# A fifth gathered block, its h rows fetched plainly as f16 halves

## The edit

Five blocks are gathered instead of four, at main blocks 12, 20, 26, 32 and 40. h is stored to memory as its f16 halves, from `hl` instead of from `h_sb`. The indirect DMAs write those halves into a buffer of their own and add nothing. The edge features of a gathered block come through the same three buffers as those of main blocks (`RUNS` is the common order). TensorE sums them with f32 hots scaled by 4096, and the fetched rows with f16 hots, into one accumulator of 192 columns; VectorE joins the halves. The order within `load` is ids for all groups, then edges, with one value load for both. The first rows fetched go to places that h_sb does not occupy. The last three tiles of h are made by VectorE.

```diff
-GATHERED = 4
-ATTACHED = (14, 24, 34, 42)
+GATHERED = 5
+ATTACHED = (12, 20, 26, 32, 40)
-FETCH_EVERY = 25
-FETCH_PER = 3
+FETCH_ROWS = 12
+SOURCES_AT = (12, 20, 26)
+SCALAR_H = 46
-RES_ROWS = 5
+RES_ROWS = 8
-        h_dram = nc.dram_tensor("h_rows", [NT * P, C], F32).ap()
+        h_dram = nc.dram_tensor("h_rows", [NT * P, 2 * C], F16).ap()
...
+            def store_h(k):
+                t0, t1 = ROWS[k].start, ROWS[k].stop
+                sp.wait_ge(hl_ready, k + 1)
+                sp.dma_start(h_dram[t0 * P:t1 * P, :].rearrange("(t p) c -> p t c", p=P), hl[:, t0:t1, :]).then_inc(h_stored, 16)
...
+            store_h(0)
+            for s in range(TURN, NT):
+                sp.wait_ge(edges_done, s - TURN + 1)
+                load(s)
+                if s == TURN:
+                    load_sources(0)
+                    store_h(1)
+                if s == TURN + 1:
+                    load_sources(1)
...
             pool.wait_ge(h_stored, 32)
+            def gather_row(r):
+                j, at = r // (GROUPS * GT), r % (GROUPS * GT)
+                if j == 0:
+                    if at == GROUPS * GT - UNDER_H:
+                        pool.wait_ge(res_ready, 1)
+                    at = (at + UNDER_H) % (GROUPS * GT)
...
+                    if j == 1:
+                        pool.wait_ge(res_ready, len(RES))
+                    if j >= 2:
+                        pool.wait_ge(edges_done, runs_until(NM + j - 2))
+                nc.gpsimd.indirect_dma_start(
+                    out=gather_rows[k][:, g, t, :], out_offset=None, in_=h_dram,
+                    in_offset=bass.IndirectOffsetOnAxis(ap=gather_src[:, j, g, t:t + 1], axis=0)).then_inc(gather_done[k], 16)
-                        nc.gpsimd.indirect_dma_start(
-                            out=gathered[k][:, g, t, :], out_offset=None, in_=h_dram,
-                            in_offset=bass.IndirectOffsetOnAxis(ap=gather_src[k][:, g, t:t + 1], axis=0),
-                            compute_op=ALU.add).then_inc(gather_done[k], 16)
...
+            def sum_gathered_rows(rows, hots, sums):
+                for t in range(GT):
+                    for g in range(GROUPS):
+                        nc.tensor.matmul(sums[GROUP * g:GROUP * (g + 1), :], hots[:, g * GT + t, :], rows[:, g, t, :],
+                                         start=False, stop=False, skip_group_check=True)
...
-                            sum_edges(gathered[k], hot[1], agg_ps[b % 2][:, 2 * C:3 * C], True).then_inc(gather_summed, 1)
...
+                        sum_edges(edge_rows(b), hot[b % 2], agg_ps[b % 2][:, 0:C], True).then_inc(edges_done, 1)
+                        if here is not None:
+                            k, s = gathered_buffer(here), run_of(NM + here)
+                            pe.wait_ge(gather_narrow, here + 1)
+                            pe.wait_ge(gather_done[k], (here // 2 + 1) * (16 * GROUPS * GT))
+                            sum_gathered_rows(gather_rows[k], gather_hot16, agg_ps[b % 2][:, 2 * C:4 * C])
+                            pe.wait_ge(gather_wide, here + 1)
+                            pe.wait_ge(edges_in[s % TURN], (s // TURN + 1) * (16 * GROUPS))
+                            sum_edges(edge_rows(NM + here), gather_hot, agg_ps[b % 2][:, 2 * C:3 * C], False).then_inc(edges_done, 1)
```

More of the change, by code:

```diff
@@ L54, in build @@
     ZW = NT * TILE_NODES
+    UNDER_H = NT - GROUPS * GT
     SAMPLES = -(-E // STEP)
@@ L60, in build @@
     GCOLS = PAIRS * 2 * GROUPS
+    assert 0 < UNDER_H < GROUPS * GT and RES_FIRST == GROUPS * GT
     SLOT_CUTS = [sum(SLOTS_AFTER[:o]) for o in range(OCTS + 1)]
@@ L100, in build, with early_words @@
         gathered = [gather_home[:, k, :, :, :] for k in range(2)]
-        gather_dst = [sb(f"gather_dst{k}", [P, GROUPS, GT], I32) for k in range(2)]
-        gather_src = [sb(f"gather_src{k}", [P, GROUPS, GT], I32) for k in range(2)]
+        gather_rows = [gathered[k].rearrange("p g t c -> p (g t c)").bitcast(F16).rearrange("p (g t c) -> p g t c", g=GROUPS, t=GT) for k in range(2)]
+        assert GATHERED * GROUPS * GT <= 5 * DK
+        sources_home = sb("sources", [P, 5 * DK], I32)
+        gather_src = sources_home[:, 0:GATHERED * GROUPS * GT].rearrange("p (j g t) -> p j g t", j=GATHERED, g=GROUPS)
+        gather_hot = sb("gather_hot", [P, GROUPS * GT, GROUP])
+        hot_words = gather_hot[:, :, :].rearrange("p t w -> p (t w)")
+        taken = [0]
+        def early_words(count):
+            taken[0] += count
+            assert taken[0] <= GROUPS * GT * GROUP
+            return hot_words[:, taken[0] - count:taken[0]]
+        gather_hot16 = sb("gather_hot16", [P, GROUPS * GT, GROUP], F16)
+        gather_rel16 = sb("gather_rel16", [P, GROUPS, GT, 2], F16)
         z_home = sb("z", [P, CHUNKS, CHUNK, ZW], F16)
@@ L109, in build @@
         rel16 = sb("rel16", [P, GROUPS, GT, 2], F16)
-        rel = [sb(f"rel{k}", [P, GROUPS, GT]) for k in range(2)]
+        rel = sb("rel", [P, GROUPS, GT])
         key2 = [sb(f"key{k}", [P, 2, 2 * TPB, 2], F16) for k in range(2)]
@@ L131, in build @@
         total = early[0:PAIRS, CONSTS_AT + 2 * P:CONSTS_AT + 3 * P]
-        stat = sb("stat", [P, 3, NT])
-        rstd = sb("rstd", [P, NT])
-        shift = sb("shift", [P, NT])
+        stat = early_words(3 * NT).rearrange("p (k t) -> p k t", k=3)
+        rstd = early_words(NT)
+        shift = early_words(NT)
         slo = lo_home[0:DP + 1, :, :, :].rearrange("p k t n -> p (k t n)")[:, 0:DK * P].rearrange("p (k n) -> p k n", n=P)
@@ L137, in build @@
         shi = z_home[0:DP + 1, :, :, :].rearrange("p k t n -> p (k t n)")[:, 0:DK * SH].rearrange("p (k n) -> p k n", n=SH)
-        s_v = sb("s_v", [DP + 1, 3, DK], I32)
-        s_key = sb("s_key", [DP + 1, 2, DK, 2], F16)
+        s_v = sources_home[0:DP + 1, 0:3 * DK].rearrange("p (a k) -> p a k", a=3)
+        s_key = sources_home[0:DP + 1, 3 * DK:5 * DK].bitcast(F16).rearrange("p (a k two) -> p a k two", a=2, two=2)
         falls = sb("falls", [DP + 1, 1])
-        hist = sb("hist", [P, PAIRS])
-        cnt = sb("cnt", [P, 2, PAIRS])
+        hist = early_words(PAIRS)
+        cnt = early_words(2 * PAIRS).rearrange("p (a q) -> p a q", a=2)
         keep = sb("keep", [P, 1])
@@ L161, in build @@
         place = sb("place", [P, GT])
-        iota_i = sb("iota_i", [P, P], I32)
+        iota_i = early_words(P).bitcast(I32)
         iota_w = sb("iota_w", [P, GROUP])
         iota_z = sb("iota_z", [P, P], F16)
-        z_marks_i = sb("z_marks_i", [P, ZW], I32)
+        z_marks_i = early_words(ZW).bitcast(I32)
         z_marks = sb("z_marks", [P, ZW], F16)
-        diff_i = sb("diff_i", [P, P], I32)
+        diff_i = early_words(P).bitcast(I32)
         ident = sb("ident", [P, P])
         ident16 = sb("ident16", [P, P], F16)
-        ones = sb("ones", [P, P])
-        base_i = sb("base_i", [P, PAIRS], I32)
+        ones = early_words(P)
+        base_i = early_words(PAIRS).bitcast(I32)
         base = sb("base", [P, PAIRS])
@@ L232, in build @@
         h_ready = sem("h_ready")
+        h_rest = sem("h_rest_by_vector")
         h_stored = sem("h_stored")
@@ L261, in build @@
         out_stored = [sem(f"out_stored{k}") for k in range(OBS)]
-        gather_in = [sem(f"gather_in{k}") for k in range(2)]
-        gather_ids_in = [sem(f"gather_ids_in{k}") for k in range(2)]
+        first_rel = sem("first_rel")
+        first_hot = sem("first_hot")
+        gather_src_in = [sem(f"gather_src_in{j}") for j in range(GATHERED)]
         gather_done = [sem(f"gather_done{k}") for k in range(2)]
         gather_rel = sem("gather_rel")
-        gather_hot = sem("gather_hot")
-        gather_summed = sem("gather_summed")
+        gather_narrow = sem("gather_narrow")
+        gather_wide = sem("gather_wide")
         gather_agg_read = sem("gather_agg_read")
@@ L316, in attached, with run_of, runs_until @@
             return ATTACHED.index(b) if b in ATTACHED else None
+        RUNS = []
+        for b in range(NM):
+            RUNS.append(b)
+            if b in ATTACHED:
+                RUNS.append(NM + ATTACHED.index(b))
+        def run_of(b):
+            return RUNS.index(b)
+        def runs_until(b):
+            return RUNS.index(b) + 1
         def gathered_buffer(j):
@@ L321, in edge_rows @@
         def edge_rows(b):
-            return edges[b % TURN]
+            return edges[run_of(b) % TURN]
         block = ctx.enter_context(nc.Block())
@@ L346, in _, with load, load_sources @@
             sp.dma_start(eps_sb[:, :], eps.partition_broadcast(P)).then_inc(w_in, 16)
-            def load(b):
-                k = b % TURN
+            def load(s):
+                starts = []
                 for g in range(GROUPS):
[L351 to L356, removed]
+                    at = RUNS[s] * GROUPS + g
+                    starts.append(sp.value_load(e_tab[0:1, at:at + 1], min_val=0, max_val=ELAST))
```

(129 more changed lines are left out.)

21 lines of the change are left out of this document (7 added, 14 removed).

## What the kernel has to compute

```python
h = relu(layernorm(x))                     # x: 6250 nodes x 96, f32
m = h[src] + edge_attr                     # 206250 edges x 96, sorted by dst
aggr = segment_sum(m, dst, num_segments=6250)
hidden = relu(aggr @ W1 + b1)              # 96 -> 192
out = x + (1 + eps) * h + hidden @ W2 + b2
```

## The kernel as it stood

| | before |
|---|---|
| median of 3 runs | 545.36 us (542.43 to 548.58) |
| profiled execution, its own time | 549.99 us |
| its span | 548.2 us |
| TensorE matmul busy | 482.2 us (88%) |
| VectorE busy | 485.2 us (89%) |
| ScalarE busy | 419.4 us (77%) |
| GpSimd busy | 337.2 us (62%) |
| chain that ended last | PE 59%, GpSimd 16%, issue 7%, ACT 7%, DMA 4% |

### One profiled run, no edit

One profiled execution on the slowest core, in us unless ns is written; L12 is line 12 of the kernel. 1 busy time (PEld: TensorE's weight loads), 2 busy tenths in 40 slices (PEclk: granted clock), 3 DMA queues, 4 the chain that ended last, 5 costly groups with the idle time before them and its releaser, 6 DMA issues.

```text
span 548.2 us, 23317 instructions
## 1 busy us (share of the span) xinstructions
PE 482.2 (88%) x9560; PEld 459.0 (84%) x9560; DVE 485.2 (89%) x712; ACT 419.4 (77%) x637; POOL 337.2 (62%) x200
## 2 busy tenths in 40 slices
PE   0426899899999969999999799999898999999995
PEld 0325799799998959898999799999898999999994
DVE  7996999899999967988999978899898889989961
ACT  0798678688887846788888668888786888888771
POOL 1310002888888888888888888888888888500000
PEclk9996999999999979999999999999999999999998
DMA  6789977988899987999899889998987898866000
GB/s 186 252 287 265 292 236 225 286 243 221 228 246 239 254 222 178 286 261 271 205 243 222 210 199 289 275 263 219 253 211 179 217 227 239 215 196 221 6 10 19
DMA packets 99109, 120.56 MB, mean 220 GB/s; under 512 B 71160, under 2 KB 72792, under 8 KB 98870
## 3 DMA queue, kind: packets, MB, share of 16 engines
q1 hardware_dynamic: 74854, 108.13, 64.5%
q0 software_dynamic: 24144, 10.89, 15.7%
HBM read 112.50 MB, written 6.48 MB: 217 GB/s over the span
## 4 chain that ended last, share of the span: by engine, by line
PE 59%; POOL 16%; issue 7%; ACT 7%; DMA 4%; DVE 3%; SPq 3%; ACTq 0%; DVEq 0%; POOLq 0%
PE agg_ps L1021 22%; PE oct_ps L1009 16%; POOL gathered_edges L490 13%; PE agg_ps L1015 12%; PE key_ps L1033 4%; PE mlp_ps L1038 3%; POOL win L461 2%; ACT adj L858 2%; ACT gathered_edges L894 2%; DMA packed_keys<-adj 1%; DMA gathered_edges<-h_rows,gather_src 1%; DVE lo_hot L561 1%; DMA gathered_edges<-in_edge_attr 1%; DMA gathered_edges<-in_dst 1%; PE key_ps L1026 1%
## 5 line engine op out<-in xcount | busy, mean ns | idle before, releaser
L858 ACT ACTIVATE adj<-oct_ps 128x784 f16<-128x784 f32 x360 | 300.0, 867 | 90.8 <-PE oct_ps L1009 86.6
L490 POOL DMA_INDIRECT gathered_edges<-h_rows,gather_src x160 | 297.4, 1859 | 48.8 <-issue 48.8
L1021 PE MATMUL agg_ps<-hl,adj 128*128 128x192 f16 x2205 | 233.9, 246 | 1.8 <-issue 1.6
L561 DVE TENSOR_TENSOR lo_hot<-iota_z,key 128x2048 f16<-128x2048 f16 x180 | 219.3, 1218 | 0.0
L1009 PE MATMUL oct_ps<-z,lo_hot 128*128 128x98 f16 x2880 | 191.8, 209 | 15.6 <-DVE lo_hot L561 6.6
L561 DVE TENSOR_TENSOR z<-z_marks,key 128x1568 f16<-128x1568 f16 x180 | 174.2, 968 | 11.0 <-PE oct_ps L1009 10.9
L1009 PEld LDWEIGHTS oct_ps<-z,lo_hot 128*128 128x128 f16 x2880 | 165.4, 99 | 18.6 <-issue 8.5
L1021 PEld LDWEIGHTS agg_ps<-hl,adj 128*128 128x128 f16 x2205 | 174.2, 98 | 4.3 <-issue 1.8
L1015 PE MATMUL agg_ps<-edges,hot 128*32 128x96 f32 x3600 | 88.4, 252 | 10.6 <-issue 8.1
L1015 PEld LDWEIGHTS agg_ps<-edges,hot 128*32 128x32 f32 x3600 | 77.7, 113 | 15.7 <-issue 8.6
L461 POOL DMA_INDIRECT win<-packed_keys,row_i x23 | 34.2, 1486 | 74.2 <-DMA gathered_edges<-in_edge_attr 62.9
(11 more groups left out here) (126 smaller groups left out, 180.8 us busy)
## 6 DMA issues: line engine op xcount, KB each, us to landing
edges<-in_edge_attr SPq DMA_DIRECT2D x180, 480.0 KB
gathered_edges<-in_edge_attr SPq DMA_DIRECT2D x16, 480.0 KB
dst<-in_dst SPq DMA_DIRECT2D x180, 5.0 KB
gathered_edges<-h_rows,gather_src POOLq DMA_INDIRECT x160
out<-ob SPq DMA_DIRECT2D x45, 48.0 KB
packed_keys<-adj SPq DMA_DIRECT2D x1, 1632.0 KB, 7.2
h_rows<-gathered_edges SPq DMA_DIRECT2D x1, 1200.0 KB, 9.1
h_rows<-gathered_edges SPq DMA_DIRECT2D x1, 1152.0 KB, 8.6
```

The lines of the kernel that those rows point to most:

```text
L490: nc.gpsimd.indirect_dma_start(out=gathered[k][:, g, t, :], out_offset=None, in_=h_dram, in_offset=bass.IndirectOffsetOnAxis(ap=gather_src ...
L561: return nc.vector.tensor_tensor(out.rearrange("p t (w two) -> p t w two", two=2), marks[0:out.shape[0], 0:width].rearrange("p (o w two) - ...
L858: return nc.scalar.activation(adj[k][:, :, 2 * OCT * o:2 * OCT * (o + 1)].rearrange("p h (t q) -> p t h q", q=2), oct_ps[:, o % 2, :].rear ...
L1021: last = nc.tensor.matmul(agg_ps[buf][:, 0:2 * C], adj[buf][:, h, :], hl[:, h, :], start=False, stop=(h == NT - 1), skip_group_check=True)
```

## On the chip

Change in run time: +1.1%.

The kernel got slower: 553.92 us (545.87 to 563.13, 27 runs) against 544.98 us (541.05 to 551.77, 27 runs), ratio 1.011, 95% interval 1.0083 to 1.0137. The profiled execution took 552.84 us with a span of 550.7 us, against 549.99 and 548.2 us before. Disturbed executions, the profiled one of the kernel before among them, are left out of the ratios.

A forecast was written before the change was run, and what follows sets the result against it. The prediction took the main loop as bound by TensorE, VectorE close behind, provided GpSimd's gathers finish in time: 545.4 - 10 - 28 + 21 = about 528 us, 8 in 10 between 517 and 544.

The forecast's parts named there:

- A main block is worth 10 us: Main loop: 44 main blocks in place of 45, the one taken out saving about 10 us.
- The four attached blocks of before: Main loop of the kernel before: main blocks with a gathered block beside them, put at 28 us, subtracted from the time.
- Five attached blocks at 4.3 us each: Main loop of the new kernel: each attached block costs 4.3 us over a plain one, 21 us added.
- Plain blocks were taken as unchanged: Main loop away from the gathered blocks: a steady period of 10.04 us, TensorE full and VectorE close behind.
- GpSimd as the condition: GpSimd's gather: 200 rows and 17 fetches from 90 us end near 437 us, ahead of main block 40 at about 475.
- a plain row at 1.3 us plus 0.3: GpSimd's row fetches: 1.3 us plus 0.3 each, against 1.86 us mean plus 0.3 us idle before.
- the end of the gathers near 437 us: GpSimd: start at 90 us, 200 rows and 17 fetches done near 437 us, before main block 40 at about 475.
- The rival that the prediction named as strongest: GpSimd: plain rows cost 2.1 us like accumulating ones, last gather ends at 546, kernel about 600 us; slower overall given 0.10.

## Afterwards

### Why the prediction was wrong

The prediction was 528 us, faster; measured were 553.92 us against 544.98, ratio 1.011. The main cause is the order of the edge loads. The change issues the four 480 KB edge loads of a block back to back within 1.9 us, and TensorE's instructions, which come by DMA in 16 KB packets, then arrive late; TensorE stands still, often in the middle of sums that wait for no data, for 20.6 us of the chain of waits instead of 10.4. With the old load order put back in the new kernel, and nothing else, it took 539.51 us, ratio 0.9881; with the bunched order put into the kernel before, and nothing else, that took 567.13 us, ratio 1.0434. The change's other parts are thus worth about 1.2%, and the load order took 2.3% away.

The load order is not the whole miss. The forecast was 26 us too low; with the old order put back 11.5 us of that remain. There the five attached blocks, the main blocks beside which a gathered block is summed, still cost 32.7 us over plain ones by the measure used below, where 21 were forecast. Its trace has pauses of 9.8 us in the loop, and loads of ids that VectorE waits for, 12.3 us on the chain; how much of the 11.5 us each of them makes stays open.

- A main block is worth 10 us: right. Plain blocks take 10.04 and 9.92 us in turn in the trace after (10.04 and 9.95 before), and one fewer is run.
- The four attached blocks of before cost 28 us over plain ones: right in size. From the sum over its own edges of the block ahead of an attached one to the same sum four blocks on (three, for the last), less 10.03 us a block, the trace gives 12.0 + 6.9 + 5.9 + 2.3 = 27.1 us. It was not asked what these 27 us were made of. Pauses with the label "issue", in which TensorE waits for nothing that the profile shows, were among them, 7.5 us, and were taken for something that ends with the old blocks. Three of them, in the middle of sums, stood on the chain of the kernel before as these lines (start us, us):

```profile
202.00 1.32 issue
...
311.22 2.99 issue
...
420.95 2.01 issue
```

- Five attached blocks at 4.3 us each, 21 us: here the prediction failed. By the same measure the five cost 10.2 + 11.8 + 7.1 + 5.2 + 5.1 = 39.4 us. The work itself seems to have been sized well: the last one, less its pause of 0.96 us, comes to 4.1 us, though that is one block. If the others are like it, the rest is pauses inside these blocks (3.55 + 3.58 + 2.32 + 1.06 + 0.96 = 11.5 us), one more pause two blocks behind one of them (1.5 us), and some 6 us, of which the lower clock behind two of the pauses can make at most 4.4, an estimate (half of the 10.2 us at 1.2 GHz less the part inside a pause).
- Plain blocks were taken as unchanged. They too stopped more often: outside the stretches just measured there were pauses of 1.0 to 2.2 us at 114, 147, 239, 389 and 476 us, 8.0 us in all, where the kernel before had two, 2.9 us.
- GpSimd as the condition, a plain row at 1.3 us plus 0.3, and the end of the gathers near 437 us: right that no block would wait. A row took 1.43 us on average, the last went out at 444 us, more than 50 us before its use. That the end came so near is in part luck: the gathers began at 71.7 us and not at 90, and took 372 us, where 217 pieces of 1.6 us had been put at 347. The rival that the prediction named as strongest, rows as dear as accumulating ones, did not come about.
- The rival that did come about was not named. The load order stood in the diff as a detail of how ids and edges are asked for, and no price was put on it, since TensorE never waits for edge rows in the rows read. It is not the edge rows that came late but other users of the same DMA engines: the code, and, when the kernel before was given the bunched loads, also a gathered row (7.9 us to land instead of 5.4).

The Trainium skill, "Runtime: NRT & Kernel Launch", section "Instruction fetch mechanics", says that the code of an engine is refilled in blocks of 16 KiB, 256 instructions, the next while the present one runs, and that the cost is mostly hidden. The packets of this trace have that size, and they start at most 274 instructions before the count at which TensorE stands still (from 175 to 449, by a count that grows by 256 a packet), which is about one block ahead; the cost is not hidden here, 20.6 us of the chain.

That the run of some 400 instructions (the block's own edge sum, the gathered rows, the gathered edges) adds to it is shown less sharply. With that run spread over more of the block and the loads still bunched, the kernel took 545.66 us. With the old load order, spreading brought nothing that can be measured (538.94 against 539.51 us): the pauses fell from 9.8 to 2.8 us, and waits for ids took their place.

The old order differs from the new one in two ways, spacing and an earlier start, and either one alone won back more than half of the loss: the bunch sent 1.6 us sooner gave 544.86 us (four executions, no interval), with 10.2 us of pauses; edge loads sent late, but 1.1 us apart, gave 543.32 us, with 2.9. So the order is shown to be the cause, but not which of the two makes how much; how the DMA engines take turns between code and edge loads was not tried.

### What to carry to other kernels

In an unrolled kernel whose instructions stream in by DMA, large loads issued back to back can make the code late, as they did here: try them spaced out, and look at a change in issue order as a change in the time of every other queue, the small loads of ids among them. An "issue" pause in the middle of a run of matmuls without a semaphore wait is worth a look at the packets of the instruction queue before anything is put down to the work. When an old cost is replaced by a new one in a sum, say first what the old one is made of; what is not the work will stay.

### What the runs showed of the hardware

In all eleven pauses listed TensorE resumed 1.25 to 1.60 us after the end of a code packet. The packet itself took about 1 us in all kernels (medians 0.96 to 1.01), so it is its start that moves. Loads of 480 KB, spaced by 1.6 us or bunched in 1.9 us, moved the same bytes and left the plain period at 10.04 us, yet the two orders lay 2.3% apart in the new kernel and 4.3% in the old. A plain gathered row of 128 x 384 bytes cost GpSimd 1434 ns on average, an accumulating one 1859 ns; 82 of the 200 plain ones took under 1.1 us, none of the 160 accumulating ones under 1.5 us.
